# First attention of a fused model: heads reshaped in the loads, next x split ahead, probabilities in pairs, row maxima split by VectorE

**Profiler page.** The page is one execution under the profiler, slowest core; times in us unless marked ns, Lnnn a source line. Parts: engine busy times, 40 slices in busy tenths (PEclk is TensorE's granted clock), DMA queues, the critical chain, the costliest instruction groups (busy, mean ns, idle before and its releaser), DMA issues. The chain is left out here.

```text
span 3213.9 us, 49570 instructions
## 1 busy us (share of the span) xinstructions
PE 2815.1 (88%) x16752; PEld 2344.1 (73%) x16752; DVE 2196.7 (68%) x4063; ACT 1816.7 (57%) x3618; POOL 1588.1 (49%) x1540
## 2 busy tenths in 40 slices
PE   7999976299997999993899678699999999996997
PEld 6888875255654888983889566477777777776886
DVE  6533455278886643347888588588888888886885
ACT  4444442177775444443555343588888888874553
POOL 3210245489997310141332377567666766672321
PEclk9999987699998999996999898799999999998998
DMA  5357427743331135532000366522222222201001
GB/s 182 146 218 284 153 58 157 159 115 96 90 89 53 73 141 202 213 114 82 1 0 1 104 239 246 183 70 70 70 70 70 70 70 70 70 24 55 0 0 53
DMA packets 246902, 334.19 MB, mean 104 GB/s; under 512 B 126102, under 2 KB 170390, under 8 KB 239766
## 3 DMA queue, kind: packets, MB, share of 16 engines
q1 hardware_dynamic: 235158, 236.10, 24.8%
q0 software_dynamic: 11520, 95.24, 8.0%
HBM read 215.51 MB, written 115.74 MB: 103 GB/s over the span
## 5 line engine op out<-in xcount | busy, mean ns | idle before, releaser
L141 PE MATMUL psum<-rounded 128*128 128x512 f32 (+3 forms) x1728 | 634.6, 367 | 148.6 <-DVE rounded L913 43.9
L2172 POOL TENSOR_TENSOR plain<-plain 128x512 f32<-128x512 f32 x512 | 517.1, 1042 | 248.4 <-DVE plain L2225 248.4
L142 PE MATMUL psum<-rounded 128*128 128x512 f32 (+3 forms) x1728 | 615.4, 356 | 0.0
L143 PE MATMUL psum<-rounded 128*128 128x512 f32 (+3 forms) x1728 | 613.3, 355 | 0.0
L141 PEld LDWEIGHTS psum<-rounded 128*128 128x128 f32 (+1 forms) x1728 | 342.5, 198 | 194.5 <-issue 118.0
L555 DVE TENSOR_TENSOR rounded<-plain,rounded 128x512 fp32r<-128x512 f32 x272 | 187.7, 691 | 381.4 <-ACT rounded L372 374.0
L2188 ACT ACTIVATE plain<-psum,plain 128x512 f32<-128x512 f32 x512 | 354.2, 692 | 164.4 <-DVE plain L2215 164.1
L2215 DVE TENSOR_REDUCE plain<-psum 128x1 f32<-128x512 f32 x512 | 351.4, 686 | 133.9 <-PE psum L2266 121.7
L143 PEld LDWEIGHTS psum<-rounded 128*128 128x128 f32 (+1 forms) x1728 | 342.0, 198 | 36.0
L142 PEld LDWEIGHTS psum<-rounded 128*128 128x128 f32 (+1 forms) x1728 | 342.9, 198 | 23.5
L1360 POOL TENSOR_TENSOR plain<-plain 128x256 f32<-128x256 f32 (+1 forms) x132 | 157.6, 1212 | 406.5 <-DVE plain L1564 381.3
(11 more groups left out here) (213 smaller groups left out, 6009.3 us busy)
## 6 DMA issues: line engine op xcount, KB each, us to landing
rounded<-qk_d SPq DMA_DIRECT2D x640, 64.0 KB, 2.0
qk_d<-rounded SPq DMA_DIRECT2D x40, 1024.0 KB, 5.4
rounded<-qk_d SPq DMA_DIRECT2D x256, 128.0 KB, 2.5
qk_d<-rounded SPq DMA_DIRECT2D x128, 128.0 KB, 3.5
y_sorted<-plain SPq DMA_DIRECT2D x19, 512.0 KB, 3.8
plain<-x_sorted SPq DMA_DIRECT2D x18, 512.0 KB, 11.3
v_d<-rounded SPq DMA_DIRECT2D x32, 256.0 KB, 3.8
rounded<-v_d SPq DMA_DIRECT2D x64, 128.0 KB, 2.7
```

Source lines behind the costliest of these rows:

```text
L141: nc.tensor.matmul(out_, w_hi, v_hi, start=start, stop=False)
L142: nc.tensor.matmul(out_, w_hi, v_lo, start=False, stop=False)
L143: return nc.tensor.matmul(out_, w_lo, v_hi, start=False, stop=stop)
L2172: nc.gpsimd.tensor_tensor(pr, pr, A.r_sum[:, at:at + 1].to_broadcast([P, SEQ]), ALU.mult).then_inc(S["norm"], 1)
```

**Old kernel.**

- time, median of 3 runs: 3215.19 us (3214.13 to 3215.49)
- time of the profiled execution: 3215.76 us
- its span: 3213.9 us
- PE (TensorE matmul) busy: 2815.1 us (88%)
- PEld (TensorE weight load) busy: 2344.1 us (73%)
- DVE (VectorE) busy: 2196.7 us (68%)
- ACT (ScalarE) busy: 1816.7 us (57%)
- POOL (GpSimd) busy: 1588.1 us (49%)

**Reference program.**

```python
x = x + 0.5 * _L0_ffn_ref(_layernorm(x), ...)
x = x + _L0_attn_ref(_layernorm(x), W1, W2, W3, Wo)      # the block that the change touches
x = x + 0.5 * _L0_ffn_ref(_layernorm(x), ...)
...
def _L0_attn_ref(emb, W1, W2, W3, Wo):                   # H = 8 heads of D = 32
    # reshape, not a transpose: a "head" is 64 tokens, cut into 512 rows of 32
    q = jnp.einsum('bse,pe->bsp', emb, W1).reshape(B, H, S, D)
    k = jnp.einsum('bse,pe->bsp', emb, W2).reshape(B, H, S, D)
    v = jnp.einsum('bse,pe->bsp', emb, W3).reshape(B, H, S, D)
    q = _rope(q)
    k = _rope(k)
    scores = jnp.einsum('bhqd,bhkd->bhqk', q, k).astype(jnp.float32) / math.sqrt(H)
    attn = jax.nn.softmax(scores, axis=-1).astype(v.dtype)
    out = jnp.einsum('bhqk,bhkd->bhqd', attn, v)
    ...
```

**Modification.**

`Qkv0` leaves `A.out` and the DRAM tensor in token order, so that a row piece of a store is 512 elements where it was 64. The loads of `Attn0` now pick the head's 64 tokens, in pieces of 64 elements, where they read rows of 512. In `Qkv0`, ScalarE and VectorE split the next sequence (and ScalarE v) ahead of the work on the current q or k. In `Attn0`, the copy that makes `pT_hi` and the subtraction that makes `pT_lo` take two tiles an instruction, with six buffers for the probabilities and their parts where there were four and five; the product with v comes one step later (`LA0`). The two small instructions that make `shift` go from GpSimd to VectorE.

```diff
-            out = R.take(4, H0, 4, SEQ // H0)
+            out = R.take(4, 4, SEQ)
...
-        qk0_d = nc.dram_tensor("qk0_d", (NBATCH, 2, H0, 4, D0 // 2, 8, HT0), F32).ap()
+        qk0_d = nc.dram_tensor("qk0_d", (NBATCH, 2, 8, 4, D0 // 2, SEQ), F32).ap()
...
-                    sp.dma_start(qk0_d[b, kind, :, :, :, c, :].rearrange("h a i s -> i (h a) s"),
-                                 A.out[rows, n % 4].rearrange("i h a s -> i (h a) s").bitcast(F32)
+                    sp.dma_start(qk0_d[b, kind, c].rearrange("a i t -> i a t"), A.out[rows, n % 4].bitcast(F32)
                                  ).then_inc(S[f"st{n % 4}"], 16)
...
@@ qkv0_scalar
             for n in range(NG2 + 1):
                 b, kind = divmod(n, 2)
+                if kind == 1 and b + 1 < NBATCH:
+                    xT_hi(b + 1)
+                if kind == 0 and b:
+                    v_hi(b - 1)
                 if n:
                     hi(n - 1)
-                if kind == 0 and b:
-                    v_hi(b - 1)
                 if kind == 1 and b + 2 < NBATCH:
                     normalise(b + 2)
-                if kind == 1 and b + 1 < NBATCH:
-                    xT_hi(b + 1)
@@ qkv0_vector
-                turn(n)
                 if kind == 0:
                     if b:
                         v_lo(b - 1)
+                    turn(n)
                     if b + 2 < NBATCH:
                         moments(b + 2)
                 else:
+                    if b + 1 < NBATCH:
+                        xT_lo(b + 1)
+                    turn(n)
                     if b + 2 < NBATCH:
                         shift(b + 2)
-                    if b + 1 < NBATCH:
-                        xT_lo(b + 1)
...
-            NQ, NV, NP, NPT = 6, 7, 4, 5
+            NQ, NV, NP, NPT = 6, 7, 6, 6
...
-        LS0, LA0 = 8, 13
+        LS0, LA0 = 8, 14
@@ attn0_sync
-                parts = [qk0_d[b, kind, h].rearrange("(p a) i c s -> p (a i) (c s)", a=2) for kind in range(2)]
-                both = [qk0_d[b, kind, h].rearrange("a i c s -> (a i) (c s)") for kind in range(2)]
+                both = [qk0_d[b, kind, :, :, :, h * HT0:(h + 1) * HT0].rearrange("c a i s -> (a i) c s")
+                        for kind in range(2)]
+                q, k = (w[:, at].bitcast(F32).rearrange("p (c s) -> p c s", c=8) for w in (A.q, A.k))
...
@@ attn0_gpsimd (its shift(n) is gone)
-                if 0 <= e < NG0:
-                    pool.wait_ge(S["pT_hi"], e + 1)
-                    pool.wait_ge(S["av"], max(e - A.NPT + 1, 0))
-                    nc.gpsimd.tensor_tensor(A.pT_lo[:, e % A.NPT], A.prob[:, e % A.NP],
-                                            A.pT_hi[:, e % A.NPT].bitcast(F32), ALU.subtract).then_inc(S["pT_lo"], 1)
+                if 0 <= e < NG0 and e % 2:
+                    to, at = (slice(e % n - 1, e % n + 1) for n in (A.NPT, A.NP))
+                    pool.wait_ge(S["pT_hi"], e // 2 + 1)
+                    nc.gpsimd.tensor_tensor(A.pT_lo[:, to], A.prob[:, at], A.pT_hi[:, to].bitcast(F32), ALU.subtract
+                                            ).then_inc(S["pT_lo"], 1)
@@ attn0_scalar
-                if 0 <= e - 1 < NG0:
+                if 0 < e <= NG0 and e % 2 == 0:
+                    to, at = (slice((e - 2) % n, (e - 2) % n + 2) for n in (A.NPT, A.NP))
                     act.wait_ge(S["prob"], e)
                     act.wait_ge(S["av"], max(e - A.NPT, 0))
-                    nc.scalar.activation(A.pT_hi[:, (e - 1) % A.NPT], A.prob[:, (e - 1) % A.NP], ACT.Copy
-                                         ).then_inc(S["pT_hi"], 1)
+                    nc.scalar.activation(A.pT_hi[:, to], A.prob[:, at], ACT.Copy).then_inc(S["pT_hi"], 1)
@@ attn0_vector
+            def shift_hi(n):
+                dve.wait_ge(S["s_read"], S_ITEM[QT0 * n + QT0 - 1] + 1)
+                if n >= 2:
+                    dve.wait_ge(S["s_ps"], M_ITEM[n - 2] + 1)
+                nc.vector.tensor_copy(A.shift[:, n % 2, :, A.NM].bitcast(F32R), A.neg_max[:, n % 3]
+                                      ).then_inc(S["shift_hi"], 1)
+
+            def shift_lo(n):
+                to = A.shift[:, n % 2]
+                dve.wait_ge(S["shift_hi"], n + 1)
+                nc.vector.tensor_tensor(to[:, :, A.NM + 1], A.neg_max[:, n % 3], to[:, :, A.NM], ALU.subtract
+                                        ).then_inc(S["shift"], 1)
...
@@ attn0_tensor, values(a)
-                pe.wait_ge(S["pT_lo"], a + 1)
+                pe.wait_ge(S["pT_lo"], a // 2 + 1)
```

More of the change, by code:

```diff
@@ L832, in qkv0_gpsimd @@
                     pool.wait_ge(S["hi"], n)
-                    full = A.by_cos[:, at].rearrange("p a (h s) -> p h a s", s=HT0)
-                    nc.gpsimd.tensor_tensor(A.out[:, slot, :, 2:4], full, A.out[:, slot, :, 0:2].bitcast(F32),
+                    nc.gpsimd.tensor_tensor(A.out[:, slot, 2:4], A.by_cos[:, at], A.out[:, slot, 0:2].bitcast(F32),
                                             ALU.subtract).then_inc(S["lo"], 1)
@@ L857, in hi @@
                 act.wait_ge(S["sum"], 2 * (n + 1))
-                nc.scalar.activation(A.out[:, slot, :, 0:2], A.by_cos[:, at].rearrange("p a (h s) -> p h a s", s=HT0),
-                                     ACT.Copy).then_inc(S["hi"], 1)
+                nc.scalar.activation(A.out[:, slot, 0:2], A.by_cos[:, at], ACT.Copy).then_inc(S["hi"], 1)
             def v_hi(b):
@@ L1065, in attn0_sync @@
                 at = n % A.NQ
-                parts = [qk0_d[b, kind, h].rearrange("(p a) i c s -> p (a i) (c s)", a=2) for kind in range(2)]
-                both = [qk0_d[b, kind, h].rearrange("a i c s -> (a i) (c s)") for kind in range(2)]
+                both = [qk0_d[b, kind, :, :, :, h * HT0:(h + 1) * HT0].rearrange("c a i s -> (a i) c s")
+                        for kind in range(2)]
+                q, k = (w[:, at].bitcast(F32).rearrange("p (c s) -> p c s", c=8) for w in (A.q, A.k))
                 if n >= A.NQ:
                     sp.wait_ge(S["sT_ps"], QT0 * (n - A.NQ + 1))
[L1070 to L1073, removed]
+                sp.dma_start(q[0:2 * D0], both[0]).then_inc(S[f"q{at}"], 16)
+                sp.dma_start(q[2 * D0:3 * D0], both[0][0:D0]).then_inc(S[f"q{at}"], 16)
+                sp.dma_start(k[0:D0], both[1][0:D0]).then_inc(S[f"k{at}"], 16)
+                sp.dma_start(k[D0:3 * D0], both[1]).then_inc(S[f"k{at}"], 16)
                 at = n % A.NV
@@ L1087, in attn0_gpsimd @@
             pool.wait_ge(S["ones"], 2)
[L1089 to L1096, removed]
             for g in range(NG0 + LS0 + 3):
                 e = g - LS0 - 3
-                n, i = divmod(g, QT0)
-                if i == 0 and 1 <= n <= NH0:
-                    shift(n - 1)
-                if 0 <= e < NG0:
-                    pool.wait_ge(S["pT_hi"], e + 1)
-                    pool.wait_ge(S["av"], max(e - A.NPT + 1, 0))
-                    nc.gpsimd.tensor_tensor(A.pT_lo[:, e % A.NPT], A.prob[:, e % A.NP],
-                                            A.pT_hi[:, e % A.NPT].bitcast(F32), ALU.subtract).then_inc(S["pT_lo"], 1)
+                if 0 <= e < NG0 and e % 2:
[3 more added lines that the diff above has]
+                                            ).then_inc(S["pT_lo"], 1)
         def attn0_scalar(act, S):
@@ L1120, in attn0_scalar @@
                     act.wait_ge(S["sT_ps"], e + 1)
-                    act.wait_ge(S["pT_lo"], max(e - A.NP + 1, 0))
+                    act.wait_ge(S["pT_lo"], max((e - A.NP) // 2 + 1, 0))
                     nc.scalar.activation(A.prob[:, e % A.NP], A.sT_ps[:, e % 2], ACT.Exp).then_inc(S["prob"], 1)
-                if 0 <= e - 1 < NG0:
+                if 0 < e <= NG0 and e % 2 == 0:
+                    to, at = (slice((e - 2) % n, (e - 2) % n + 2) for n in (A.NPT, A.NP))
                     act.wait_ge(S["prob"], e)
                     act.wait_ge(S["av"], max(e - A.NPT, 0))
-                    nc.scalar.activation(A.pT_hi[:, (e - 1) % A.NPT], A.prob[:, (e - 1) % A.NP], ACT.Copy
-                                         ).then_inc(S["pT_hi"], 1)
+                    nc.scalar.activation(A.pT_hi[:, to], A.prob[:, at], ACT.Copy).then_inc(S["pT_hi"], 1)
                 b, r = divmod(g - LA0 - 10, S0)
@@ L1181, in add_mix @@
                 nc.vector.tensor_tensor(xs, xs, A.mix_ps, ALU.add).then_inc(S["x_new"], 1)
+            dve.wait_ge(S["zero"], 1)
             for g in range(NG0 + TAIL0):
@@ L1190, in attn0_vector @@
                 n, i = divmod(g, QT0)
+                if i == 0 and 1 <= n <= NH0:
+                    shift_hi(n - 1)
+                if i == 1 and 1 <= n <= NH0:
+                    shift_lo(n - 1)
                 if i == 2 and 1 <= n <= NH0:
```

**Estimate beforehand.** The prediction took TensorE's idle time and the wait for stores to limit the projections, and GpSimd the heads: 3215 - 50 (projections) - 16 (heads) = 3149 us, with a range from 3118 to 3180.

**Outcome.** Change in run time: +3.1%.

The kernel became slower: 3313.39 us (median of 4 runs, 3310.15 to 3315.09) against 3214.66 us for the kernel before on the same chip (4 runs). The ratio is 1.0306, with a 95% interval from 1.0288 to 1.0324. The profiled execution has a span of 3308.2 us where before had 3213.9, 94.3 us more.

A forecast was written before the change was run, and what follows sets the result against it.

The forecast's parts named there:

- The price of the two instructions: Heads, VectorE: two more instructions near 155 ns each, giving 5.1 us a head before any wait.
- a saving for GpSimd alone: Heads, GpSimd: subtracting two tiles at once takes 2381 ns, so a head costs GpSimd 4.8 us where it cost 5.7.
- The 16 us from the heads: Heads: GpSimd is the limit; relieved, a head takes 5.4 to 5.5 us, 0.25 us less for each of 64.
- The 50 us from the projections: Projections: splitting the next x first and storing q and k in 2 KB pieces gain 50 us together.
- The first half: Projections: splitting the next x first takes away most of the 36 us that TensorE stands idle.
- The drain behind it: After the projections: the first scores' wait for the stores shrinks from 48.5 to about 15 us with 2 KB pieces.
- way to the other side: Heads: small load pieces become the limit at 6.8 us a head, ending at 3235 us; slower by over 0.2%: chance 0.04.
- its likely case: Heads: loads in 256-byte pieces raise the DMA share from 0.35 to some 0.6, still behind six buffers.

**Why the prediction was wrong.**

The prediction was 3149 us, faster; the kernel took 3313.39 us, slower. The main cause is the two small instructions that split the row maxima. On VectorE, in the form of a copy from SBUF to SBUF and a subtraction of two SBUF operands, they are held up by GpSimd's subtractions, and TensorE, whose turn of the maxima needs them, waits behind. With nothing changed but their form, three reductions with one SBUF operand each on the same engine at the same place, the kernel took 3171.91 us: the hold costs 141.5 us, and 137 of them lie in the 64 heads (356.4 us instead of 493.4). What ends the hold shows in the trace of the changed kernel: 97 of its 128 small instructions took over 0.4 us, and each of the 97 ended within 0.04 us of the end of one of GpSimd's subtractions.

**The price of the two instructions: the step that failed.** The prediction gave VectorE "two instructions more, near 155 ns each", by the row of a copy of the same size out of PSUM, and from that 5.1 us a head before any wait. They took 913 and 1284 ns at the mean, up to 2.2 and 2.4 us, and a head took 7.71 us. As reductions they took 143 to 152 ns at the median: the size of 155 ns was right for an instruction that isn't held. The trace of before had a warning. In the projections VectorE adds a constant to 128x4 elements, SBUF to SBUF, while GpSimd is at work:

```profile
L902 DVE TENSOR_SCALAR ln_var<-ln_mv 128x4 f32<-128x4 f32 x5 | 10.2, 2047 | 0.2
```

Four elements a partition in 2047 ns, where the shortest of the eight such instructions takes 170 ns in that trace. One of them ran from 545.43 to 547.47 us, and GpSimd's subtraction beside it from 545.05 to 547.44 us. A small instruction with a long mean should have been read as a wait.

The Trainium skill (SBUF - State Buffer, section "Who interferes with whom") says that VectorE and GpSimd share one pair of SBUF ports, held by one of them for a whole instruction: a copy or cast in a mode that uses both ports takes it, a VectorE instruction with two SBUF inputs contends with a GpSimd instruction that reads SBUF, and a reduction never contends. The runs agree: 913 ns at the mean for the cast, 1284 ns for the subtraction, 159 ns at most for 192 reductions. In which mode the cast ran no trace shows.

**What the pairs did to it.** The change also let GpSimd subtract two tiles of probabilities in one instruction. The prediction counted this as a saving for GpSimd alone. It also lengthens what a VectorE instruction may run into, from 1.3 to 2.4 us. The split on VectorE alone, put into the kernel before, took 3271.7 us, 56.4 us more than before. With the whole change but single tiles the kernel took 3215.63 us (like the one before it, a single run), and with the pairs as well 3313.39 us, 97.8 us more. With the small instructions on GpSimd the pairs did no such harm: 3174.91 us. So the split on VectorE costs time alone, the pairs alone cost none, and together they cost most.

**The 16 us from the heads.** The prediction took GpSimd as the limit there, 96.53 us busy of 100, and expected 0.25 us a head when it was relieved. With the hold gone a head took 5.57 us (reductions) or 5.63 us (small instructions on GpSimd) against 5.65 before, 5 us or 1 us for all 64. This term was at least three times too large even without the hold. GpSimd was relieved, to 0.80 and 0.86 busy from 700 to 1000 us in these two runs, and no other engine was over 0.88 busy there. The granted clock, 1.00 before, was 0.94 and 0.97. What sets the pace of the heads now was not found.

**The 50 us from the projections.** The prediction expected them from splitting the next x first and from storing q and k in pieces of 2 KB. The first half came, the second mostly did not: the first scores started 40.6 us earlier. TensorE's wait for the next x fell from 36.4 to 11.5 us, and its last projection started at 562.2 us where it had at 595.2 us. The fall of the wait covers 25 of these 33 us. The granted clock rose from 0.76 to 1.00 at the same time and a projection's matmul took 415 ns at the mean instead of 501, which the prediction did not count; how much of the other 8 us is the clock's, no run shows. The drain behind it was forecast to shrink from 48.5 to 15 us but stayed at 40.9 us: the stores go out at 217 GB/s where it was 168, but the DMA engines are still 0.89 busy, and there are as many bytes to write (128 stores of 128 KB of q and k) in a shorter stage. No run takes the order of the splits and the size of the pieces apart.

**The loads in pieces of 256 bytes.** They were the forecast's way to the other side, at 6.8 us a head, a price that no row gives, and even its likely case had the DMA share at 0.6. That the kernel came out slower, as this rival said, is not for its reason. They weren't the cause: with the hold gone the share was 0.35 from 700 to 1000 us where it had been 0.33, at nearly the same pace of heads. A load of 128 KB landed in 2.6 us at the median in the changed kernel, where it had taken 2.4.

**Gains and losses together.** Without the hold the change wins some 40 us ahead of the heads and up to 5 us in them, and ends at 3172 us. With the hold it ends at 3313 us.

**What to carry to other kernels.**

Before a small instruction goes from GpSimd to VectorE, look at its operands and at what GpSimd runs meanwhile: here a copy or a two-operand subtraction in SBUF took as long as GpSimd's instruction still ran, up to 2.4 us for 0.15 us of work, and in one case 4.2 us across four of them. A reduction over an axis of length one did the same copy without the hold. A longer instruction on GpSimd may save it time and charge it to VectorE, most of all where TensorE, in order, stands behind the small one. Take the price of an instruction from a row with its own kind of operands, and where a small one has a long mean, look in the timeline whether it ends when another engine's instruction ends.

**What the runs showed of the hardware that was not expected.**

The hold works in both directions. VectorE's product that normalises the attention's output has two SBUF operands; with the split done by reductions it took 2824 ns at the median where before it took 1270. GpSimd's subtractions took 2396 ns at the median and 3356 at most, and the seven of them over 3 us are those that began while this product was running; each ended 2.2 us after the product did. Rows of that run:

```profile
L1172 DVE TENSOR_TENSOR plain<-plain x8: 1224/2824/2837, 667.4 to 981.7; 128x1024 f32<-128x1024 f32 x8
```

```profile
L1094 POOL TENSOR_TENSOR rounded<-plain,rounded x128: 2362/2396/3356, 619.5 to 975.5; 128x1024 fp32r<-128x1024 f32 x128
```

With eight of them in the kernel, about 12 us of VectorE's time are still lost so (an estimate: eight times the difference of the medians); whether the heads would be faster without that was not tried.

A wait of TensorE can cost more than its length: after 2.61 us of idle time at 801 us in the changed kernel, the mean clock granted was 0.56 and 0.68 of full speed for the next 4.4 us, between its two levels of 1.2 and 2.4 GHz, and a matmul of the scores that took 0.40 us before the wait took 0.63 us. The sum of these waits doesn't decide it: with single tiles TensorE waited 70.1 us for the small instructions and its clock from 700 to 1000 us was 0.98, with reductions it waited 10.3 us and the clock was 0.94.
